# The order in which a shared accumulator bank changes hands, and unused products on TensorE

## The edit

In the order of TensorE's calls: the transposes of the first half of the next sequence's row maxima go from unit 6, behind the output product, to the end of unit 5; the features' transposes of unit 0 go ahead of the weighting, with one unused product of 512 columns into bank 7 before them; the values' product goes ahead of the weighting of unit 2. Four unused products of 512 columns are added in the first two units of step 0, and one of 256 columns in each of units 2 to 7 of step -1, all into bank 6. The other engines follow: VectorE rotates the keys before it normalizes in unit 5, ScalarE negates the maxima in unit 5 and copies the values back first in unit 2, and GpSimd makes the token scales a unit later and the sums for the sorted rows in unit 3 of the next step instead of unit 7.

```diff
         def rows_due(i, u, par):
-            if u == 7 and has(i - 1) and has(i + 1):
-                yield i - 1, 1 - par
+            if u == 3 and has(i) and has(i - 2):
+                yield i - 2, par
...
# ScalarE
+                    if u == 2 and has(i) and has(i + 1):
+                        values_back(act, i + 1, 1 - par)
                     if u in (2, 3) and has(i - 1) and has(i):
...
                         side_copies(act, (denom, numer)[u - 2], (32, 0)[u - 2], ((0, avs[:, 0:T]), (1, avs[:, T:2 * T])))
-                    if u == 2 and has(i) and has(i + 1):
-                        values_back(act, i + 1, 1 - par)
...
-                    if u == 5 and has(i) and has(i + 2):
-                        high_half(act, i + 2, 1, k_sum, k_hi)
-                    if u == 6 and has(i + 1):
+                    if u == (5 if has(i) else 6) and has(i + 1):
                         negate(act, i + 1, 0)
                         if not has(i):
                             m_row(act, 0, 0)
+                    if u == 5 and has(i) and has(i + 2):
+                        high_half(act, i + 2, 1, k_sum, k_hi)
# GpSimd
-                    if u == 0 and has(i + 3):
+                    if u == (1 if has(i) else 0) and has(i + 3):
                         token_scales(pool, i + 3)
# TensorE
+                    if u == 0 and has(i) and has(i + 2):
+                        bank_free(pe)
+                        keep_warm(1, 7)
+                        features(pe, i + 2)
+                    if u == 2 and has(i) and has(i + 1):
+                        values(pe, i + 1)
...
                     if u == 6 and has(i - 1) and has(i):
                         finish(pe, i - 1)
-                    if u == 6 and has(i + 1):
-                        turn_maxima(pe, i + 1, 1 - par, 0)
+                    if falls(i, u, -1, 6):
+                        turn_maxima(pe, 0, 0, 0)
                     if u >= 2 and has(i):
                         weigh(pe, i, par, u - 2)
-                    if u == 2 and has(i) and has(i + 1):
-                        values(pe, i + 1)
+                    if u == 5 and has(i) and has(i + 1):
+                        turn_maxima(pe, i + 1, 1 - par, 0)
...
+                    if i == 0 and u < 2:
+                        keep_warm(2, 6)
                     if u >= 2 and has(i + 1):
                         maxima(pe, i + 1, 1 - par, u - 2)
+                        if not has(i):
+                            keep_warm(1, 6, T)
...
-                    if u == 0 and has(i) and has(i + 2):
-                        features(pe, i + 2)
# VectorE
+                    if u == 5 and has(i) and has(i + 2):
+                        rotate(dve, i + 2, MISC, k_pe, k_tmp, k_sum)
                     if u == 5 and has(i + 3):
                         token_biases(dve, i + 3)
...
                         for c in range(2):
                             normalize(dve, i - 1, c)
-                    if u == 5 and has(i) and has(i + 2):
-                        rotate(dve, i + 2, MISC, k_pe, k_tmp, k_sum)
```

## What the kernel has to compute

```python
x = x + xattn(layernorm(x), ctx)                 # delays, top 11, by Fourier products
h = rmsnorm(layernorm(x))
q = rope((h @ Wq.T).heads)                       # 16 heads of 8
latent = layernorm(h @ Wdkv.T)                   # 64 wide
k = rope((latent @ Wuk.T).heads)
v = (latent @ Wuv.T).heads
attn = softmax(where(causal, q @ k.T / sqrt(8), -inf))
x = layernorm(x) + (attn @ v) @ Wo.T
x = x + expert[argmax(gate(rmsnorm(x)))](rmsnorm(x))
```

## Where the time went without the edit

| | |
|---|---|
| time, median of 3 runs | 344.64 us (343.55 to 353.23) |
| the profiled execution's own time | 336.24 us |
| its span | 334.2 us |
| its mean granted TensorE clock | 0.831 of full |
| TensorE matmul busy | 268.5 us (80%) |
| VectorE busy | 187.7 us (56%) |
| GpSimd busy | 161.1 us (48%) |
| ScalarE busy | 148.6 us (44%) |

### Profiler output for the unedited kernel

The page is one execution under the profiler, slowest core; times in us unless marked ns, Lnnn a source line. Parts: engine busy times, 40 slices in busy tenths (PEclk is TensorE's granted clock), DMA queues, the critical chain, the costliest instruction groups (busy, mean ns, idle before and its releaser), DMA issues. The chain is left out here.

```text
span 334.2 us, 6251 instructions
## 1 busy us (share of the span) xinstructions
PE 268.5 (80%) x1914; PEld 153.6 (46%) x1914; DVE 187.7 (56%) x523; ACT 148.6 (44%) x352; POOL 161.1 (48%) x341
## 2 busy tenths in 40 slices
PE   2738957875998879977979889897986964999892
PEld 2313455622544434543434443443443522489892
DVE  3657725565473953675684493494375465166651
ACT  1202014125267656638535844853757741144430
POOL 8378405122536326327534813723636465247675
PEclk9969985696599975699585975896799876899997
DMA  7910040121011010012011011101101015223320
GB/s 265 384 43 1 2 112 0 41 53 33 2 28 38 10 33 24 2 32 66 2 31 35 32 28 30 41 20 35 44 0 35 3 55 207 86 82 107 96 69 19
DMA packets 19168, 18.60 MB, mean 56 GB/s; under 512 B 2736, under 2 KB 16560, under 8 KB 19008
## 3 DMA queue, kind: packets, MB, share of 16 engines
q1 hardware_dynamic: 15744, 10.22, 10.8%
q10 hardware_dynamic: 2016, 4.83, 4.0%
q0 software_dynamic: 1376, 3.16, 2.8%
HBM read 8.77 MB, written 5.34 MB: 42 GB/s over the span
## 5 line engine op out<-in xcount | busy, mean ns | idle before, releaser
L652 POOL TENSOR_SCALAR_AFFINE_SELECT arena<-arena 128x256 f32<-128x256 f32 x128 | 51.3, 427 | 99.3 <-ACT arena L526 99.1
L1208 DVE TENSOR_REDUCE mx<-PS 128x4 f32<-128x1024 f32 (+1 forms) x48 | 58.3, 1216 | 49.3 <-PE PS L835 49.0
L814 PE MATMUL PS<-arena,vst 128*64 128x256 f32 (+1 forms) x512 | 68.6, 399 | 6.8 <-POOL arena L652 6.8
L526 ACT ACTIVATE arena<-PS 128x768 f32<-128x768 f32 x64 | 51.5, 808 | 38.6 <-PE PS L800 38.1
L814 PEld LDWEIGHTS PS<-arena,vst 128*64 128x64 f32 x512 | 36.7, 161 | 37.3 <-issue 19.4
L1107 PE MATMUL PS<-second,vst 128*128 x152 | 31.5, 296 | 0.0
L832 PE MATMUL PS<-ks,qs 32*128 32x256 f16 (+1 forms) x256 | 21.6, 274 | 7.4 <-DVE mx L1208 5.6
L800 PE MATMUL PS<-qs,ks 33*128 33x256 f16 (+1 forms) x256 | 25.0, 280 | 2.0 <-DMA qs<-mneg 2.0
L835 PE MATMUL PS<-causal,identb 128*128 128x256 bf16 (+1 forms) x96 | 26.4, 363 | 0.0
L770 POOL DMA_INDIRECT out<-vst,where x19 | 18.8, 992 | 13.4 <-DVE vst L1478 8.9
L941 PE MATMUL PS<-fx,w 128*128 128x512 f32 x40 | 23.1, 735 | 0.0
(11 more groups left out here) (199 smaller groups left out, 494.1 us busy)
## 6 DMA issues: line engine op xcount, KB each, us to landing
vst<-sorted_rows SPq DMA_DIRECT2D x19, 128.5 KB, 2.0
qs<-parts SPq DMA_DIRECT2D x64, 32.0 KB
ks<-parts SPq DMA_DIRECT2D x60, 32.0 KB
sorted_rows<-blank SPq DMA_DIRECT2D x4, 385.5 KB, 3.3
w<-pack ACTq DMA_DIRECT2D x1, 1040.5 KB, 9.6
X<-x SPq DMA_DIRECT2D x4, 256.0 KB, 8.7
second<-pack ACTq DMA_DIRECT2D x4, 256.0 KB, 10.4
w<-pack ACTq DMA_DIRECT2D x1, 674.0 KB, 7.4
```

The source lines that it names most:

```text
L526: act.activation(probs[:, u % RING, :].rearrange("p (j c) -> p j c", j=2), EX[u % 2], ACT.Exp, scale=SCALE).then_inc(exp_ok, 1)
L652: pool.affine_select(out=blocks, in_=blocks, compare_op=ALU.is_ge, fill=0.0, base=0, pattern=[[0, 2], [1, P]], channel_multiplier=-1).then ...
L814: ins = pe.matmul(weighted(b)[SIDE * j:SIDE * j + SIDE, u // 4, at:T], vst[:, par, key, h, :], probs[:, u % RING, (T + P) * j + first:(T + ...
L1208: dve.tensor_reduce(mx[:, par, of_tile, 2 * slot:2 * slot + 2 * heads].rearrange("p (m j) -> p m j", j=2), max_banks(b, v).rearrange("p j ...
```

## A guess before measuring

It took TensorE to bound the main loop, often at its lower clock; -5 - 14 + 3 + 8 + 1 = -7 us from the profiled 336.24 us, and another 4 us off for the unprofiled runs, gave 334 us, range 321 to 348.

## On the chip

The kernel now needs 7.7% less time.

| | before | changed |
|---|---|---|
| median of 10 executions | 347.12 us (343.55 to 355.93) | 319.35 us (317.45 to 328.18) |
| the profiled execution's own time | 336.24 us | 323.31 us |
| its span, its mean granted clock | 334.2 us, 0.831 | 320.3 us, 0.905 |
| matmul busy | 268.5 us | 262.5 us |

The ratio of the changed kernel to the one before is 0.923, with a 95% interval of 0.9181 to 0.928: faster by 7 to 8%. The profile after is of one of the longer executions of the changed kernel, and the profile before of a short one for its kernel, so the two traces show less than half of the 27.8 us between the medians.

The account below looks back on a forecast made before the run.

Parts of the forecast that it names:

- That the maxima's transposes, laid ahead of the output product, no longer wait for the bank: Unit 6 on TensorE: transposes put before the output product would save about 5 of the 8.7 us of waits.
- 0.6 in each step had been allowed: Behind the output product: the placement product was expected still to wait about 0.6 us.
- That the clock rises with it: TensorE's main loop: with the waits in unit 6 shortened, half of some 65 us at 1.2 GHz would go.
- half of the 65 us at the low clock go, or 14 us: Main loop, about 75 to 259 us: 32 us times (1 - 0.87/1.55), from one weighting's durations, a gain of 14 us.
- the forecast allowed 4 us for that: Unprofiled runs, at 344.64 us, seemed to hold more low-clock time than the profiled 336.24 us; another 4 us taken off.
- other engines' waits: Waits of other engines that the slow clock hid were to take back about 3 us of the gain.
- The added products: Unused products: six on TensorE's path cost 8 us; those in steps 0 and -1 cost 1 us net.
- The rival: Waits of about a microsecond remain, clock falls as often, products add 8 to 14 us: about 350 us; slower by over 2%, chance 0.12.

## Looking back

### Why the prediction was right in its cause and wrong in its size

The kernel was forecast faster, at 334 us with a range of 321 to 348 us. It took 319.35 us, 27.8 us less than the 347.12 us of before, where 11 had been forecast. Faster was right; the time fell below the range.

**The main cause** is the order on the engines. With all of the new order and none of the added products the kernel took 319.95 us, beside 342.29 us for the one before on the same chip; with all the products in the old order it took 348.95 us. In the old order TensorE waited in unit 6, the seventh of a step's eight units, for VectorE to clear the small bank that all the small products share: four waits of 1.77 us and two shorter ones. Behind three of the four its granted clock was down from 2.4 to 1.2 GHz within 1.7 us, and it stayed there for up to some 17 us (from 122 to 139 us in the profile of before). A wait of 1.32 us for GpSimd's mask, at 158 us, had a fall behind it too, and such waits became more when the first kind was taken away.

**That the maxima's transposes, laid ahead of the output product, no longer wait for the bank** was right. The six waits of 8.7 us are gone, and the placement product behind the output product waits 0.9 us in two waits, where 0.6 in each step had been allowed. Not forecast were two other waits for VectorE: for the maxima it has to reduce they grew from 5.6 to 8.0 us, and for the rotated keys 1.9 us are new. Both falls of the clock that the changed kernel has left between 81 and 250 us stand behind a pair of them (1.01 and 1.41 us, then 0.86 and 1.41 us). No run takes this pair away, so what it still costs is open.

**That the clock rises with it** was right in kind. This was shown by filling the wait of unit 6 with unused products in the old order: the transposes came no sooner after the output product (2.46 us in both kernels), yet the median was 336.16 us instead of 347.47, at mean clocks of 0.846 to 0.871 instead of 0.764 to 0.81. In its trace the clock fell five times between 93 and 262 us, each time within 2.2 us behind a wait for the mask, and never behind a filled one. The Trainium skill, "TensorE: Matmul & The Clock Gate", section "HAM oscillation — how this bites in real kernels", tells of a kernel whose every tile starts cold behind a DMA wait of several microseconds. The pattern agrees with this case's traces; but here the waits at the falls of the kernel before, from 100 us on, were of 1.3 to 2.4 us and for VectorE or GpSimd, with shorter ones near them.

**The step that failed is the term "half of the 65 us at the low clock go, or 14 us", and the base it was taken from.** From 81 to 250 us the time at the low clock fell from 68 to 24 us in the two profiles, by two thirds instead of half. The 65 us were read from the clock row as 14 slices under 9; the row has 13, and the granted clock of 0.80 from 75 to 259 us makes some 73 us. More weighs that the profile of before is of an execution of 336.24 us at a clock of 0.831, where the median of ten is 347.12 us; the forecast allowed 4 us for that. In the middle of another seven executions of the same kernel, one had a span of 345.4 us at 0.798, that is 345.4 x 2 x 0.202 = 140 us at the low clock, where the profiled one had 113. An execution of the changed kernel of 319.08 us (span 316.2 us, clock 0.914) has 54. So some 86 us at the low clock went, where the forecast priced 32. The price of a low-clock microsecond is read from the kernel before by itself: spans of 348.7 us at 0.768 and 332.7 us at 0.845, on one chip, are 162 and 103 us at the low clock, so 59 us of it made 16 us of time, 0.27 us each. The forecast's 0.44, from one weighting's durations, less the 3 us that it gave back to other engines' waits, comes to 0.34: the price was somewhat too high, the amount far too low. An estimate from these: (140 - 54) x 0.27 = 23 us by the clock, where the forecast had 14 - 3 + 4 = 15; by the waits 8.7 - 0.9 = 8 us, or 3.5 if what the other two waits for VectorE grew by is taken off; less up to 5 for the added products. That is 22 to 31 us, and 27.8 were measured.

**The second wait was overlooked.** The forecast dealt with GpSimd's moved work only by "other engines' waits take back 3". With the maxima's transposes put first alone, the kernel took 336.0 us beside 347.47, some half of the gain: TensorE waited 8.9 us in six waits for the mask (6.8 in four before), behind row sums and token scales that GpSimd made ahead of its masks. GpSimd's part alone gave nothing, 348.65 us beside 342.97; the two together 324.07 us beside 342.97. Where the weighting had waited 1.32 us for the mask with the first part alone, it waited 0.37 us with both: GpSimd's moves kept the first from turning into a new wait.

**The added products** were put at 8 us of cost for the steps and 1 for the front. This term was too large as well: the whole change took 319.35 us, the order without them 319.95 us, though the rounds differ and the ratios to the kernel before (0.923 and 0.951) would even give them a gain. A product in a step takes 1.12 us at the high clock, six of them 6.7 us. With them and the order the kernel took 325.16 us, without them 319.95 us on the same chip; the ranges overlap, so a cost of up to 5 us is possible, not shown. The products in front gain: with order and front 316.46 us against 319.95 on that chip. In the changed kernel the clock stays at 1.0 through step 0, where the order alone ran at 0.66 from 81.2 to 105.4 us. The shortest median of all was that of the kernel with the new order and the products in front only.

**The rival** that the clock would fall as often and the products only add their time, 350 us, is what the old order with the products did (348.95 us, with the six waits for the bank at 9.5 us), not the changed kernel.

### What to carry to other kernels

Where an engine with two clock levels idles for a microsecond or two in every step, price the stretch behind it, not only the wait: read the clock from the moment of the wait until it is back. When a buffer passes among several users, put first the one whose reader is free soonest, and then look for the next wait in line; here the second was on another engine, either mended alone gave half or nothing, and a third is still there. Take such waits away before adding work to hold the clock up, and take the base of a forecast from the median executions, not from the one that was profiled.

### What was not expected of the hardware

Short waits were enough for a fall: in the kernel before the clock was at 1.2 GHz within two microseconds of three waits of 1.77 us, and of 1.32 us for the mask. Not every such wait did it. The fourth of 1.77 us had the weighting behind it at the full clock (0.87 us), and the granted clock stayed at 1.0 until the wait for the mask, ten microseconds later:

```profile
148.19 0.38 PE L844 MATMUL PS<-ident,mx 128*8 128x128 f32 x2 [1.77 <-DVE XN L1175]
148.50 0.87 PE L814 MATMUL PS<-arena,vst 128*64 128x256 f32 x8
```

What tells the two cases apart no run shows. The same kernel on the same chip varied by 16 us (334.78 to 350.76), and its mean clock with it (0.845 to 0.768), so that one execution of it says little.
